# Low parts of the weight pieces of the first attention: split between VectorE and GpSimd, or on VectorE alone

## The chip, the cores and the metric

The kernel runs on all 8 cores of one Trainium2 chip, each core with its own two of the 16 sequences. The metric is the device time of the slowest core in microseconds (us). A profiled execution gives, for the slowest core, the busy time of each engine, a timeline, and what each wait ended on. Engines are called PE (TensorE), DVE (VectorE), ACT (ScalarE), POOL (GpSimd) and SP (SyncE, whose queue issues most DMAs).

## What is computed

The reference chains two blocks on x (16 x 128 x 256) and a context ctx of the same shape, here cut to what matters:

```python
# block 0: attention of x over itself, ctx injected; 16 heads of 64
h = Wqkv_i @ x[:, :, part_i] + Winj_i @ ctx[:, :, part_i]     # i = 0, 1: 128 positions each
q, k, v = split(h, 3)
prob = softmax((q + r_w_bias) . k * 64 ** -0.5)
x = layernorm_over_channels(Wo @ (prob . v) + bo + x)
# block 1: twice a cross attention over ctx, 16 heads of 128, then an MLP
for i in (1, 2):
    h = layer_norm(x)
    kh, vh = ctx @ wk_i + bk_i, ctx @ wv_i + bv_i              # plus one bias key and value
    x = x + softmax((h @ wq_i + bq_i) . kh / sqrt(128)) . vh @ wo_i + bo_i
x = x + gelu(layer_norm(x) @ w_fc1 + b_fc1) @ w_fc2 + b_fc2
```

## The kernel before

Every product with a weight is made from three matmuls (`three_pass`, lines 161 to 163). A float32 operand is cut into a high part, rounded to the engine's fast format, and a low part, the rest: high times low, low times high and high times high are added in PSUM. Activations are cut where they leave PSUM. Weights are cut in pieces of 128 partitions x 1024 columns, which SP loads into a ring of four raw slots (line 384). ACT makes the high part of all 1024 columns (line 520). The low part is raw minus high, and two engines share it: DVE takes the first columns (line 739) and POOL the rest (line 444).

How many columns DVE takes is said by `lo_dve`: 448 for most pieces (POOL 576), 640 for those of the two cross attentions (POOL 384), and all 1024 for those that are listed in `DVE_ALONE`. For a piece of that list POOL does nothing, and PE (`wait_split`) and SP (before it reuses a raw slot) wait for DVE's part alone.

```python
def lo_dve(piece):
    if piece in DVE_ALONE:
        return PIECE
    return LO_DVE_CROSS if piece in CROSS_PIECES else LO_DVE
```

The order of the work on each engine is written out by hand, in tables. `SPLIT_SELF` has an entry for each of the 8 pairs of heads of the first attention (pairs 0 to 7, two batches in each, called steps s = 2p and 2p + 1), with four lists of pieces: early, middle, late and last. `SPLIT_BRIDGE` has the five pieces that are cut in the stretch between the first attention and the first cross attention, called the bridge here. Piece names: v0 and qk are value and query/key weights of the first attention, wo0 its output weights, kv and qo the key/value and query/output weights of the cross attentions.

A pair of the first attention goes like this.

- PE (`scores0`, line 1046; `transposes0`, line 1056; `weighted0`, line 1071): scores of both batches into four banks; values of the pair before; projections of later pairs; then the transposes of the probabilities, in four groups: A of batch 0, B of batch 0, A of batch 1, B of batch 1 (A and B are the two heads of the pair); projections; the output product of the pair before.
- DVE: four row maxima (line 839), then the low parts left over from the pair before (its late and last pieces), then for batch 0 the reciprocals of the sums (line 847) and the scaling of probs A (line 851, two instructions), then the middle pieces, then the same for batch 1, then the low parts of the projections and the copies of the transposed probabilities (line 774).
- ACT: the exponentials (line 602), the high parts, and copies out of PSUM.
- POOL: for each batch the scaling of probs B (line 481), which waits until DVE has scaled probs A of that batch, and its share of the low parts, early and middle pieces ahead of the pair's two scalings, late and last pieces behind them.

In the bridge DVE makes the layer norms of the first block and of the next one. Its low parts stand between the steps of these norms: kv 0 4 and qo 0 0 ahead of the first, kv 0 5 between the statistics and the scaling of the rows (lines 780 to 791), kv 0 6 ahead of the scale and offset (line 797), kv 0 7 behind the low part of the normed rows (line 807), for which the first query projection on PE waits.

Of the kernel before, what the change touches and what calls it, by code (L numbers as in the profile page):

```python
# [46 lines left out]
HALVES = [("k", 0), ("q", 0), ("k", 1), ("q", 1)]  # L47
DIRECT = HALVES
SPLIT_AHEAD = [("v0", 0, 0)]
DVE_ALONE = [("v0", 0, 0), ("v0", 0, 1), ("kv", 1, 6)]  # L50

SPLIT_SELF = [([("v0", 0, 1)], [], [("qk", 2)], [("wo0",)]), ([], [("qk", 3)], [("v0", 1, 0)], []),
              ([], [("qk", 4)], [("v0", 1, 1)], []), ([], [("qk", 5)], [], []), ([], [("qk", 6)], [("qk", 7)], []),
              ([], [], [("kv", 0, 0)], []), ([], [("kv", 0, 1)], [("kv", 0, 2)], []), ([], [("kv", 0, 3)], [], [])]
SPLIT_BRIDGE = [("kv", 0, 4), ("qo", 0, 0), ("kv", 0, 5), ("kv", 0, 6), ("kv", 0, 7)]
# [3 lines left out]
               {1: [("qo", 1, 1)], 2: [("kv", 1, 7)], 3: [("qo", 1, 2)], 5: [("qo", 1, 3)], 6: [("mlp", 0)], 7: [("qo", 1, 4)],  # L59
                8: [("mlp", 1)], 9: [("qo", 1, 5)], 10: [("mlp", 2)], 11: [("qo", 1, 6)], 12: [("mlp", 3)], 13: [("qo", 1, 7)]}]  # L60
SPLIT_BETWEEN = [("kv", 1, 5), ("kv", 1, 6)]


def in_steps(split, steps):

    return [piece for step in range(steps) for piece in split.get(step, [])]
# [3 lines left out]
RING = SPLIT_AHEAD + [piece for parts in SPLIT_SELF for part in parts for piece in part] + SPLIT_BRIDGE  # L70
RING += in_steps(SPLIT_CROSS[0], STEPS) + SPLIT_BETWEEN + in_steps(SPLIT_CROSS[1], STEPS)
PIECES = DIRECT + RING
# [12 lines left out]
# [4 lines that stand above are left out]
# [3 lines left out]
def pooled(count):  # L92

    return sum(piece not in DVE_ALONE for piece in RING[:count])

# [76 lines left out]
def build(nc, d, out):  # L172
    with ExitStack() as ctx:
# [137 lines left out]
        def wait_split(eng, piece):  # L311

            eng.wait_ge(split_lo_dve, NUMBER[piece] + 1)
            if piece not in DVE_ALONE:
                eng.wait_ge(split_lo_pool, pooled(NUMBER[piece] + 1))
# [113 lines left out]
        def _(pool):  # L429
# [4 lines left out]
            def split(piece):  # L434

                if piece in DVE_ALONE:
                    return
                hi, lo = hi_lo(piece)
                cut = slice(columns(piece, lo_dve(piece)), columns(piece))
                if HI_ACT > LO_DVE:  # L440
                    pool.wait_ge(split_hi_act, NUMBER[piece] + 1)
                if HI_ACT < PIECE:
                    pool.wait_ge(split_hi_dve, NUMBER[piece] + 1)
                pool.tensor_tensor(lo[:, cut], raw_of(piece)[:, cut], hi[:, cut].bitcast(F32), ALU.subtract).then_inc(split_lo_pool, 1)  # L444
# [9 lines left out]
            def bias_k(ly):  # L454

                if ly:
                    pool.wait_ge(s_done, H * ly)
                for b in range(B):
                    pool.tensor_copy(k_sb[:, :, b, P:P + 1], param(ly, BIAS_K).rearrange("p (h o) -> p h o", o=1)).then_inc(bias_k_ready, 1)
# [32 lines left out]
            for ly in range(LAYERS):  # L492
# [4 lines left out]
                if ly == 0:  # L497
                    bias_k(1)
                    for piece in SPLIT_BETWEEN:
                        split(piece)  # L500
# [3 lines left out]
        def _(act):  # L504
# [8 lines left out]
            def split(piece):  # L513

                i = NUMBER[piece]
                act.wait_ge(raw_in[i % RAW_SLOTS], 16 * (i // RAW_SLOTS + 1))
                wait_slot(act, piece)
                hi, _ = hi_lo(piece)
                cut = slice(0, columns(piece, HI_ACT))
                act.activation(hi[:, cut], raw_of(piece)[:, cut], ACT.Copy).then_inc(split_hi_act, 1)  # L520

            def evac(job):

                n, (kind, *at) = JOB[job], job
                bank = bank_of(n)
                if kind == "V":
                    return
                act.wait_ge(proj_done, n + 1)
                if kind in ("q0", "k0"):
                    p = at[0]  # L530

                    wait(act, s0_done, 4 * (p - 1))
                    if kind == "q0":
                        act.activation(flat4(q0_hi[p % 2][:]), bank[:], ACT.Identity, bias=rwb[:, p:p + 1]).then_inc(q0_hi_ready, 1)
                    else:
                        act.activation(flat4(k0_hi[p % 2][:]), bank[:], ACT.Copy, scale=0.125).then_inc(k0_hi_ready, 1)
                elif kind == "v0":
                    half_, c, b = at
                    act.activation(v0_sb[:, b, c, 512 * half_:512 * half_ + 512], bank[:], ACT.Copy).then_inc(v0_ready, 1)
                elif kind == "K":  # L540
                    ly, j = at
                    if ly:

                        act.wait_ge(s_done, H * (ly - 1) + 2 * j + 2)
                    for i in range(2):
                        head = 2 * j + i
                        ins = act.activation(k_sb[:, head, :, 0:P], bank[:, 256 * i:256 * i + 256].rearrange("p (b t) -> p b t", b=B),  # L547
                                             ACT.Identity, bias=param(ly, BK, head, 1))
                    ins.then_inc(k_ready, 1)
                else:  # L550
                    ly, h = at
                    u = unit(ly, h)
                    wait(act, s_done, u - 1)
                    act.activation(flat(q_sb[h % 2]), bank[:, 0:256], ACT.Identity, bias=param(ly, BQ, h, 1),
                                   scale=SCALE).then_inc(q_ready, 1)
# [16 lines left out]
            def scale_offset(n):  # L572

                act.wait_ge(hT_done, KT * n + 2)
                for half, ready in ((hT_hi[:, 1], hT1_hi_ready), (hT[:, 1, :], hT1_ready)):
                    act.activation(half, TB[0][:, 0:256], ACT.Identity, bias=ln[:, 4 * n + 3:4 * n + 4],
                                   scale=ln[:, 4 * n + 1:4 * n + 2]).then_inc(ready, 1)
# [87 lines left out]
            for ly in range(LAYERS):  # L665
# [35 lines left out]
                if ly == 0:  # L701
                    evac(next(evac_next))
                    split(SPLIT_BETWEEN[0])
                scale_offset(ly + 1)
                if ly == 0:
                    evac(next(evac_next))
                    split(SPLIT_BETWEEN[1])
                for job in evac_next:
# [17 lines left out]
        def _(dve):  # L726
            def split(piece):

                i, (hi, lo) = NUMBER[piece], hi_lo(piece)
                if HI_ACT < PIECE:  # L730
                    dve.wait_ge(raw_in[i % RAW_SLOTS], 16 * (i // RAW_SLOTS + 1))
                    wait_slot(dve, piece)
                    cut = slice(columns(piece, HI_ACT), columns(piece))
                    dve.tensor_copy(hi[:, cut], raw_of(piece)[:, cut]).then_inc(split_hi_dve, 1)
                    if HI_ACT < LO_DVE:
                        dve.wait_ge(split_hi_dve, i + 1)
                dve.wait_ge(split_hi_act, i + 1)
                cut = slice(0, columns(piece, lo_dve(piece)))
                dve.tensor_tensor(lo[:, cut], raw_of(piece)[:, cut], hi[:, cut].bitcast(F32), ALU.subtract).then_inc(split_lo_dve, 1)  # L739
# [63 lines left out]
            def normed_low(n):  # L803

                dve.wait_ge(hT1_hi_ready, n + 1)
                dve.wait_ge(hT1_ready, n + 1)
                dve.tensor_tensor(hT_lo[:, 1], hT[:, 1, :], hT_hi[:, 1].bitcast(F32), ALU.subtract).then_inc(hT_lo_ready, 1)  # L807
# [115 lines left out]
            for ly in range(LAYERS):  # L923
# [28 lines left out]
                if ly == 0:  # L952
                    split(SPLIT_BETWEEN[0])
                normed_low(ly + 1)
                if ly == 0:
                    evac(next(evac_next))
                    split(SPLIT_BETWEEN[1])

# [381 lines left out]
```

## Time and profile before

| | |
|---|---|
| median of 3 runs | 250.22 us (249.94 to 251.35) |
| profiled execution, time | 250.05 us |
| its span on the slowest core (core 5) | 248.1 us |
| spans of the eight cores | 247.0 to 248.1 us |
| first attention, pairs 1 to 7 | about 25 to 98 us |
| bridge | about 98 to 120 us |
| two cross attentions and the MLP | about 120 to 248 us |

In a row of a timeline, the first number is the start in us from the start of the span, the second the time of the row in us, then engine, line and operation, what is written from what is read, and the shape; in brackets the idle time of the engine ahead of the row, and what ended it. Rows of PE overlap, since matmuls are pipelined: the spacing of their starts tells more than their length. A group "x4" is four instructions.

### The profile page before, as it was taken

The page shows a single profiled execution, that of the slowest core. Times are in us where ns is not written, and L with a number is a line of the kernel's source. Part 1 is how long each engine was busy: PE and PEld are TensorE (multiplying, and loading weights), DVE is VectorE, ACT ScalarE, POOL GpSimd, SP SyncE. Part 2 cuts the span into 40 slices and gives each one's busy share as a digit, 9 for nine tenths or more (in the row PEclk, how much of TensorE's full clock was granted, in tenths as well). Part 3 has the DMA queues.
Part 4 walks back from the last instruction along what each step waited for, and adds up shares of the span by engine and source line. Part 5 has one row for each costly group of instructions (what it writes and reads, how often), then busy time and mean ns, then how long its engine had stood idle before and what let it go on. Part 6 is the DMA issues. An engine that isn't in the chain of part 4 may idle for free.

```text
span 248.1 us, 5659 instructions; the slowest of 8 cores (247.0 to 248.1 us)
## 1 busy us (share of the span) xinstructions
PE 240.7 (97%) x1962; PEld 220.2 (89%) x1962; DVE 174.2 (70%) x378; ACT 187.6 (76%) x489; POOL 99.5 (40%) x107
## 2 busy tenths in 40 slices
PE   8999999999999999999899999999999999998895
PEld 8876887877978878889899999999999999997895
DVE  1268989497779987559576767967946798964641
ACT  3389988686979995657886888965798899965480
POOL 0003764452426555224563345642257456620100
PEclk9999999999999999999999999999999999999999
DMA  6983352327802404524583733553455266400001
GB/s 140 282 253 118 122 179 73 101 87 102 180 15 87 154 18 170 169 89 141 140 212 112 188 139 90 158 187 98 113 172 169 98 209 199 50 4 0 0 3 42
DMA packets 10075, 30.17 MB, mean 122 GB/s; under 512 B 1120, under 2 KB 2880, under 8 KB 10048
## 3 DMA queue, kind: packets, MB, share of 16 engines
q1 hardware_dynamic: 9616, 28.25, 38.9%
q10 hardware_dynamic: 432, 1.57, 3.3%
q8 instruction: 16, 0.26, 0.5%
q14 instruction: 11, 0.09, 0.2%
HBM read 29.54 MB, written 0.28 MB: 120 GB/s over the span
## 4 chain that ended last, share of the span: by engine, by line
PE 80%; DVE 8%; ACT 4%; DMA 4%; issue 2%; SPq 1%; POOL 1%; ACTq 0%; DVEq 0%; POOLq 0%
PE bank L161 16%; PE bank L163 15%; PE bank L162 15%; PE bank L1198 6%; PE bank L1116 5%; PE bank L1056 5%; PE bank L1071 5%; PE bank L1046 4%; DMA raw<-in_w 4%; PE bank L1107 3%; DVE short_lo L739 2%; ACT v_sb L677 1%; PE bank L1247 1%; PE bank L1253 1%; PE bank L1248 1%
## 5 line engine op out<-in xcount | busy, mean ns | idle before, releaser
L444 POOL TENSOR_TENSOR short_lo<-raw,short_hi 128x576 fp32r<-128x576 f32 (+1 forms) x27 | 35.6, 1320 | 39.1 <-ACT short_hi L520 38.9
L481 POOL TENSOR_TENSOR pB<-pB,rsumB 128x512 f32<-128x512 f32 x16 | 18.4, 1153 | 42.3 <-DVE pA L851 21.3
L520 ACT ACTIVATE short_hi<-raw 128x1024 fp32r<-128x1024 f32 x30 | 31.7, 1056 | 1.7 <-DMA raw<-in_w 1.7
L467 POOL TENSOR_TENSOR v_sb<-v_sb,c_rsum 128x256 f32<-128x256 f32 x32 | 19.5, 611 | 31.7 <-DVE c_rsum L823 31.7
L677 ACT ACTIVATE v_sb<-bank,c_nmax 128x129 f32<-128x129 f32 x64 | 23.0, 365 | 8.7 <-DVE c_nmax L932 8.2
L739 DVE TENSOR_TENSOR short_lo<-raw,short_hi 128x448 fp32r<-128x448 f32 (+2 forms) x30 | 25.3, 843 | 3.4 <-ACT short_hi L520 3.4
L444 POOL TENSOR_TENSOR long_lo<-raw,long_hi 128x384 fp32r<-128x384 f32 (+1 forms) x17 | 20.4, 1199 | 10.1 <-ACT long_hi L520 9.9
L161 PE MATMUL bank<-q0h,long_hi 128*128 128x256 f32 x64 | 20.7, 323 | 0.7 <-DVE q0h L807 0.6
L929 DVE COPY v_sb<-bank 128x256 f32<-128x256 f32 x32 | 13.6, 425 | 9.9 <-PE bank L1107 9.0
L1198 PE MATMUL bank<-k_sb,v_sb 128*128 128x129 f32 x128 | 19.9, 277 | 0.1
L547 ACT ACTIVATE k_sb<-bank,small 128x256 f32<-128x256 f32 x32 | 13.4, 471 | 8.3 <-PE bank L163 7.9
L671 ACT ACTIVATE av_hi<-bank,small 128x256 fp32r<-128x256 f32 x32 | 15.2, 476 | 5.8 <-PE bank L1116 4.7
L1116 PE MATMUL bank<-v_sb 128*128 128x128 f32 x128 | 19.5, 274 | 0.1
L161 PE MATMUL bank<-c_lo,short_hi 128*128 128x256 f32 x64 | 19.1, 298 | 0.0
L161 PE MATMUL bank<-long_lo,av_hi 128*128 128x256 f32 x64 | 18.3, 286 | 0.4 <-DVE av_lo L815 0.4
L161 PE MATMUL bank<-short_lo,c_hi 128*128 128x256 f32 x64 | 18.4, 287 | 0.3 <-ACT k_sb L547 0.3
L815 DVE SCALAR_TENSOR_TENSOR av_lo<-bank,small,av_hi 128x256 fp32r<-128x256 f32 x32 | 15.4, 480 | 4.3 <-ACT av_hi L671 3.8
L602 ACT ACTIVATE pA<-bank,nmaxA 128x256 f32<-128x256 f32 x32 | 14.9, 478 | 4.3 <-DVE nmaxA L839 4.2
L520 ACT ACTIVATE long_hi<-raw 128x1024 fp32r<-128x1024 f32 x17 | 18.0, 1060 | 0.0
L162 PE MATMUL bank<-q0h,long_lo 128*128 128x256 f32 x64 | 18.0, 281 | 0.0
L162 PE MATMUL bank<-c_hi,short_lo 128*128 128x256 f32 x64 | 18.0, 281 | 0.0
L163 PE MATMUL bank<-q0h,long_hi 128*128 128x256 f32 x64 | 18.0, 281 | 0.0
(166 smaller groups left out, 861.7 us busy)
## 6 DMA issues: line engine op xcount, KB each, us to landing
raw<-in_w SPq DMA_DIRECT2D x47, 512.0 KB, 4.5
v_sb<-in_w_halves SPq DMA_DIRECT2D x4, 256.0 KB, 7.2
v_sb<-shift_dram ACTq DMA_DIRECT2D x2, 512.0 KB, 5.9
u_raw<-in_out_biases SPq DMA_DIRECT2D x6, 128.0 KB, 9.3
shift<-shift_dram SPq DMA_DIRECT2D x1, 512.0 KB, 7.1
shift<-shift_dram ACTq DMA_DIRECT2D x1, 512.0 KB, 7.8
X<-in_x SPq DMA_DIRECT2D x1, 256.0 KB, 2.8
u_raw<-in_u SPq DMA_DIRECT2D x1, 256.0 KB, 6.2
```

Source lines behind the costliest of these rows:

```text
L161: pe.matmul(out, w_hi, m_lo, start=start, stop=False, skip_group_check=skip)
L162: pe.matmul(out, w_lo, m_hi, start=False, stop=False, skip_group_check=skip)
L163: return pe.matmul(out, w_hi, m_hi, start=False, stop=stop, skip_group_check=skip)
L444: pool.tensor_tensor(lo[:, cut], raw_of(piece)[:, cut], hi[:, cut].bitcast(F32), ALU.subtract).then_inc(split_lo_pool, 1)
L467: pool.tensor_tensor(cp[i][:, :, 0:P], cp[i][:, :, 0:P], factor, ALU.mult).then_inc(norm_done, 1)
L481: pool.tensor_tensor(probs[1][b][:], probs[1][b][:], factor, ALU.mult).then_inc(normB_done, 1)
L520: act.activation(hi[:, cut], raw_of(piece)[:, cut], ACT.Copy).then_inc(split_hi_act, 1)
L677: ins = act.activation(cp[u % 3][:, b, :], SB[u % 2][:, 256 * b:256 * b + P + 1], ACT.Exp, bias=c_nmax[:, u % 3, b:b + 1], accum_out=c_sum ...
L739: dve.tensor_tensor(lo[:, cut], raw_of(piece)[:, cut], hi[:, cut].bitcast(F32), ALU.subtract).then_inc(split_lo_dve, 1)
L815: dve.scalar_tensor_tensor(half_of(av_lo, u), weighted(u), param(ly, BIAS_V, h - 4, 1), half_of(av_hi, u).bitcast(F32), ALU.add, ALU.subtr ...
L1116: ins = pe.matmul(weighted(u)[:, P * b:P * b + P], v_sb[:, b, P * (h - 3):P * (h - 3) + P], cpT[u % 2][:, b, :], start=True, stop=True)
L1198: ins = pe.matmul(SB[u % 2][:, 256 * b:256 * b + P + 1], q_sb[u % 2][:, b, :], k_sb[:, h - 1, b, :], start=True, stop=True)
```

## The change

One table is changed. `DVE_ALONE` held three pieces (the two of the first attention's values that come first, and kv 1 6). It now holds these, all pieces of the first attention and all of the bridge: 18 more. For each of the 18 DVE makes the low part of all 1024 columns, and POOL's instruction goes. The pieces of the cross attentions and of the stretch between them are shared as before.

```diff
-DVE_ALONE = [("v0", 0, 0), ("v0", 0, 1), ("kv", 1, 6)]
 
 SPLIT_SELF = [([("v0", 0, 1)], [], [("qk", 2)], [("wo0",)]), ([], [("qk", 3)], [("v0", 1, 0)], []),
               ([], [("qk", 4)], [("v0", 1, 1)], []), ([], [("qk", 5)], [], []), ([], [("qk", 6)], [("qk", 7)], []),
               ([], [], [("kv", 0, 0)], []), ([], [("kv", 0, 1)], [("kv", 0, 2)], []), ([], [("kv", 0, 3)], [], [])]
 SPLIT_BRIDGE = [("kv", 0, 4), ("qo", 0, 0), ("kv", 0, 5), ("kv", 0, 6), ("kv", 0, 7)]
...
 SPLIT_BETWEEN = [("kv", 1, 5), ("kv", 1, 6)]
+DVE_ALONE = SPLIT_AHEAD + [piece for parts in SPLIT_SELF for part in parts for piece in part] + SPLIT_BRIDGE + [("kv", 1, 6)]
```

On DVE no instruction changes its place; the splits change their width. This is DVE's order in pair 3, from the maxima of batch 1 to the second scaling (rsum are the sums' reciprocals, pA0 probs A of batch 0; the first split is of v0 1 1, left by pair 2, the second of qk 5):

```order
 L839 TENSOR_REDUCE nmaxA<-bank4 128x2
 L839 TENSOR_REDUCE nmaxB<-bank5 128x2
-L739 TENSOR_TENSOR short_lo1<-raw3,short_hi1 128x448
-L847 RECIPROCAL rsumA<-sumsA 128x2
-L847 RECIPROCAL rsumB<-sumsB 128x2
-L851 TENSOR_SCALAR pA0<-pA0,rsumA 128x256 x2
-L739 TENSOR_TENSOR short_lo2<-raw0,short_hi2 128x448
+L739 TENSOR_TENSOR short_lo1<-raw3,short_hi1 128x1024
+L847 RECIPROCAL rsumA<-sumsA 128x2
+L847 RECIPROCAL rsumB<-sumsB 128x2
+L851 TENSOR_SCALAR pA0<-pA0,rsumA 128x256 x2
+L739 TENSOR_TENSOR short_lo2<-raw0,short_hi2 128x1024
```

Only the two widths differ; the reciprocals and the scaling between them stand where they were.

On POOL the splits go and the scalings of probs B (pB0 of batch 0, pB1 of batch 1) follow each other. This is POOL's order in pairs 2 and 3:

```order
 L486 TENSOR_TENSOR v_sb<-v_sb 32x128
-L444 TENSOR_TENSOR short_lo0<-raw2,short_hi0 128x576
 L481 TENSOR_TENSOR pB0<-pB0,rsumB 128x512
 L481 TENSOR_TENSOR pB1<-pB1,rsumB 128x512
-L444 TENSOR_TENSOR short_lo1<-raw3,short_hi1 128x576
 L459 COPY k_sb<-small 128x16 x2
-L444 TENSOR_TENSOR short_lo2<-raw0,short_hi2 128x576
 L481 TENSOR_TENSOR pB0<-pB0,rsumB 128x512
 L481 TENSOR_TENSOR pB1<-pB1,rsumB 128x512
```

Behind the first attention POOL has nothing to do until it adds a bias to the normed rows. DVE's order in the bridge, from the norm's statistics to the low part of the normed rows, has the two wider splits of kv 0 5 and kv 0 6:

```order
-L739 TENSOR_TENSOR short_lo0<-raw1,short_hi0 128x448
+L739 TENSOR_TENSOR short_lo0<-raw1,short_hi0 128x1024
 L788 RECIPROCAL rstd<-std 128x2
 L791 TENSOR_SCALAR pTA0<-X,mv,rstd 128x256 x2
 L764 TENSOR_TENSOR v_sb<-bank1,v0_sb 128x2x256
-L739 TENSOR_TENSOR short_lo1<-raw2,short_hi1 128x448
+L739 TENSOR_TENSOR short_lo1<-raw2,short_hi1 128x1024
 L797 TENSOR_SCALAR q0h0<-bank5,small 128x256
 L797 TENSOR_SCALAR pTB0<-bank5,small 128x256
```

Both stand where they stood, each ahead of a step of the norm.

## Rows read from the trace of the kernel before

**Rows 1.** The page: busy us, share of the span, instructions of three engines.
```profile
PE 240.7 (97%) x1962; PEld 220.2 (89%) x1962; DVE 174.2 (70%) x378; ACT 187.6 (76%) x489; POOL 99.5 (40%) x107
```
**Rows 2.** Timeline of PE: pair 3, then the last group of pairs 4 and 5.
```profile
53.27 0.40 PE L161 MATMUL bank<-short_lo,z_hi 128*128 128x512 f32 x1
...
55.10 0.60 PE L1056 MATMUL bank<-small,pB 128*128 128x128 f32 x4
55.53 0.60 PE L1056 MATMUL bank<-small,pA 128*128 128x128 f32 x4
56.07 0.66 PE L1056 MATMUL bank<-small,pB 128*128 128x128 f32 x4
...
66.54 0.60 PE L1056 MATMUL bank<-small,pB 128*128 128x128 f32 x4
...
77.11 0.66 PE L1056 MATMUL bank<-small,pB 128*128 128x128 f32 x4
```
**Rows 3.** Timeline of POOL: end of pair 0, pair 3, the last of pair 4.
```profile
24.72 1.42 POOL L444 TENSOR_TENSOR short_lo<-raw,short_hi 128x576 fp32r<-128x576 f32 x1
...
53.13 1.29 POOL L481 TENSOR_TENSOR pB<-pB,rsumB 128x512 f32<-128x512 f32 x1 [2.46 <-DVE pA L851]
54.98 1.04 POOL L481 TENSOR_TENSOR pB<-pB,rsumB 128x512 f32<-128x512 f32 x1 [0.56 <-DVE pA L851]
...
65.16 1.04 POOL L481 TENSOR_TENSOR pB<-pB,rsumB 128x512 f32<-128x512 f32 x1 [0.56 <-DVE pA L851]
```
**Rows 4.** Timeline of DVE: the two splits and the two scalings of pair 3.
```profile
51.65 0.61 DVE L739 TENSOR_TENSOR short_lo<-raw,short_hi 128x448 fp32r<-128x448 f32 x1
...
52.37 0.62 DVE L851 TENSOR_SCALAR pA<-pA,rsumA 128x256 f32<-128x256 f32 x2
52.90 0.62 DVE L739 TENSOR_TENSOR short_lo<-raw,short_hi 128x448 fp32r<-128x448 f32 x1
...
53.84 1.00 DVE L851 TENSOR_SCALAR pA<-pA,rsumA 128x256 f32<-128x256 f32 x2
```
**Rows 5.** Groups by line and shape, DVE: busy us, mean ns | idle us before them.
```profile
L739 DVE TENSOR_TENSOR short_lo<-raw,short_hi 128x1024 fp32r<-128x1024 f32 x3 | 3.7, 1218 | 1.9 <-ACT short_hi L520 1.9
```
**Rows 6.** Timeline of DVE: splits of qk 2 and wo0, then pair 4's second reciprocals.
```profile
24.96 1.66 DVE L739 TENSOR_TENSOR short_lo<-raw,short_hi 128x448 fp32r<-128x448 f32 x1
...
28.93 0.81 DVE L739 TENSOR_TENSOR long_lo<-raw,long_hi 128x448 fp32r<-128x448 f32 x1
...
64.31 0.17 DVE L847 RECIPROCAL rsumB<-sumsB 128x2 f32<-128x2 f32 x1 [0.54 <-ACT pB L602]
```
**Rows 7.** Timeline of DVE in the bridge, from the split of kv 0 5 on.
```profile
111.24 0.59 DVE L739 TENSOR_TENSOR short_lo<-raw,short_hi 128x448 fp32r<-128x448 f32 x1
112.10 0.17 DVE L788 RECIPROCAL rstd<-std 128x2 f32<-128x2 f32 x1 [0.27 <-ACT std L570]
...
113.56 1.44 DVE L739 TENSOR_TENSOR short_lo<-raw,short_hi 128x448 fp32r<-128x448 f32 x1
...
116.89 1.49 DVE L807 TENSOR_TENSOR q0h<-pTB,q0h 128x256 fp32r<-128x256 f32 x1
```
**Rows 8.** Timeline of POOL in the bridge: its share of kv 0 7.
```profile
116.68 1.42 POOL L444 TENSOR_TENSOR short_lo<-raw,short_hi 128x576 fp32r<-128x576 f32 x1 [2.16 <-ACT short_hi L520]
```
**Rows 9.** Timeline of PE: the first query projection, second half.
```profile
118.43 0.39 PE L161 MATMUL bank<-q0h,long_hi 128*128 128x256 f32 x1 [0.61 <-DVE q0h L807]
```
**Rows 10.** Waits up to 125 us: us in total, times, longest us.
```profile
ACT short_hi L520 <- DMA raw<-in_w: 1.7, 1, 1.7
```

## The prediction

> **What bounds the kernel now.** I read the page's busy shares first, then the timelines of PE, POOL and DVE through one pair of the first attention, then the stretch between the two attentions, and last the waits on weight loads. PE is busy for 240.7 of 248.1 us, DVE for 174.2 and POOL for 99.5 [rows 1]. From the shares alone one would say that DVE has 74 us to spare and that nothing it is given could matter. The stage says otherwise. In each pair p of the first attention (pairs 0 to 7) a chain runs around the loop: PE's scores, the maxima on DVE, the low part left behind by the pair before (a split of 128x448), the scaling of probs A of batch 0, one more split, the scaling of probs A of batch 1, then probs B of batch 1 on POOL, then PE's last group of transposes, which I call B1. In pair 3 the groups ahead of B1 start 0.43 us apart, and B1 starts 0.54 us after its neighbour, at 56.07 [rows 2]. That is 0.05 us after POOL ended probs B of batch 1 (54.98 + 1.04 = 56.02) [rows 3]. So B1 already waits for POOL, by some 0.1 us, and what is added ahead of it on DVE is added to PE.
>
> **What the change does there.** 18 pieces lose their POOL split and get a DVE split of 1024 columns in place of 448. PE, ACT and SP keep every instruction in its place. A split of 448 columns takes 0.61 us when POOL is quiet [rows 4], one of 1024 takes 1.22 us (the mean of three) [rows 5]: 0.61 us more for each. Of the 18, 12 lie on the chain above: two in each of pairs 1, 2, 3, 6 and 7, one in pairs 4 and 5. One (qk 2) ends pair 0, five lie in the bridge.
>
> *Pair 3, step by step.* The second split started at 52.90 and would end by 53.51 [rows 4]; with two splits longer by 0.61 each it ends at 54.73. Probs B of batch 0 may start on POOL once probs A of batch 0 is scaled. Before, that was at 53.13, in the middle of the second split, and took 1.29 us where the next took 1.04 [rows 3]: it lost about what was left of the split. I read this as POOL being held until the two-input operation of DVE is over. Now it can start at 53.74, is held until 54.7 and ends about 55.65, where it ended at 54.42 before. The scaling of probs A of batch 1 was itself lengthened, 1.00 us where the same two instructions took 0.62 a little earlier [rows 4]; it ended 0.42 us after POOL was done. So it ends about 56.06 in place of 54.84, probs B of batch 1 follows 1.22 us later, and B1 too. Each longer split is passed on in full: 2 x 0.61 = 1.22 us.
>
> *The other pairs.* Pairs 2, 6 and 7 repeat pair 3, each with both splits: four pairs give 4.88 us. Pair 5 has one split on the chain, and its B1 at 77.11 is late as well [rows 2]: 0.61. In pair 4, with one split, POOL was done at 65.16 + 1.04 = 66.20 [rows 3] and B1 started at 66.54 [rows 2]. Less the 0.05 us from end to start seen in pair 3 that leaves 0.29 us of slack, so 0.61 - 0.29 = 0.32. Pair 1 gains something too. The split of qk 2 in front of its maxima took 1.66 us [rows 6], because POOL was at work on the same piece from 24.72 for 1.42 us [rows 3]; alone the 1024 columns take 1.22, 0.44 less. The maxima behind it need PE's scores as well, which are not earlier, so the gain lies between 0 and 0.44; I take 0.2. Then wo0 goes from 0.81 [rows 6] to 1.22, 0.41 more, and qk 3 adds 0.61: pair 1 gives 0.41 + 0.61 - 0.2 = 0.82. The loop's sum is 4.88 + 0.61 + 0.32 + 0.82 = 6.63 us.
>
> *What stays covered.* The nearest reader of a longer split that is not on this chain is the value projection of pair 3. Its piece was split from 51.65 on [rows 4], so it will be ready at 52.87 in place of 52.26, and PE reads it at 53.27 [rows 2]: 0.4 us of cover are left. Raw slots come free up to 1.2 us later. ACT waited for a raw piece once before 125 us, for the first one [rows 10], so later loads have room, and no queue on SP meets another order. POOL's 18 splits give back nothing by themselves: POOL was idle for 148.6 of 248.1 us [rows 1], and its next work waits for DVE.
>
> *The bridge.* Two terms. The split of kv 0 5 at 111.24 took 0.59 [rows 7] and gets 0.63 longer. Behind it the rows' reciprocal had idled 0.27 for ACT [rows 7], so it moves by 0.36 at most. PE needs that piece at about the same time. I take 0.3 us, with 0 and 0.6 as bounds. Against this, the low part of the normed rows (116.89, 128x256) took 1.49 us [rows 7] while POOL worked on kv 0 7 from 116.68 for 1.42 us [rows 8], and PE sat idle for 0.61 us until it came [rows 9]. With POOL quiet that idle time goes: -0.61. The split of kv 0 6 at 113.56 goes from 1.44 [rows 7] to 1.22, which only pays for part of what kv 0 5 put in front of it. The bridge gives -0.3.
>
> *The sum.* 6.63 - 0.3 = 6.3 us on the profiled execution's 250.05 us (span 248.1 and 1.95 around it): 256.35. That execution is 0.17 us under the median of the three runs, 250.22, so the figure for a median is 256.4 us, 2.5% slower.
>
> *A rule that speaks the other way.* POOL and DVE do stand in each other's way here: the splits at 24.96 and 113.56 took 1.66 and 1.44 us in place of 0.61 [rows 6, 7]. The Trainium skill, Perfetto Trace Analysis, Optimizing Scalar/DVE Operations, says that GpSimd and VectorE share an SBUF read port, so that handing work from the one to the other might not help. By that rule taking the work back costs nothing; by the rows it does where the two did not overlap. Of the 12 chain splits only wo0's (0.81) and that of qk 2, ahead of pair 1's chain, show an overlap with a POOL split; those of pair 3 took 0.61 [rows 4], with POOL's part done long before.
>
> **The rivals.**
> *1. POOL isn't held by a long DVE split; slower, but by half.* Then only DVE's own order delays probs A of batch 1. In pair 3 it would start at 53.84 + 1.22 = 55.06, take 0.62 and end at 55.68: 0.84 later in place of 1.22. Pair 4's second scaling waited 0.54 us for ACT [rows 6], so there the longer split would cost nothing, and I put pairs 1 and 5 at nothing as well. 4 x 0.84 = 3.4, less 0.6 in the bridge: 2.8 us, 252.9. For it: POOL's 1.29 us could also be two engines sharing a port at lower speed. Against it: the loss of 0.25 us is close to what was left of the split and no more.
> *2. The shared port was the price, and it is gone; faster.* The place is pair 1 and the bridge: qk 2 gives back 0.44 us, kv 0 6 0.22, the normed rows' low part 0.61. It decides if PE's B1 has room for 1.2 us in each pair, so that none of the 12 splits reaches it: -1.3 us, and up to -2.5 if the full lengthening (1.05, 0.83 and 0.61) was on the path: 247.7 to 249.0. Against it: B1 starts within 0.05 us of POOL's end [rows 2, 3].
> *3. No change that can be measured.* Spans on POOL are rough; if probs B really ended 1 us sooner than shown, the loop would have that slack and 250 us would stay. Against it: where POOL ended 0.29 us earlier, in pair 4, B1 started on its own time, as a true end would have it.
>
> **How the numbers follow.** A measurement of this kernel can tell about 0.5%, or 1.25 us, from no change. The forecast gets 0.70. Rival 1 gets 0.16, since one row's 0.25 us carries the hold. Rival 2 gets 0.06 and rival 3 0.05. What lies above 258 gets 0.03: all 12 splits in full (7.3 us) and the bridge without its gain (0.3) make 257.8. Slower is 0.70 + 0.16 + 0.03 = 0.89. The range reaches from rival 1's 252.8 to 258.0.
>
> **What would show it.** In the new profile DVE should show 18 more rows of 1024 columns at about 1.22 us and POOL no split between 23 and about 120 us. Right: in pairs 2, 3, 6 and 7 B1 starts about 1.7 us after its neighbour or the groups before it share that wait, PE's idle time there names POOL's probs B, and the second scaling of probs A ends 0.4 us after POOL's first probs B. The bridge's last low part should take about 0.4 us. Wrong: probs B of batch 0 running at 1.04 us across a DVE split (rival 1), pairs as long as before (rivals 2 and 3), or PE waiting for a split of a piece, which I hold to be covered by 0.4 us.

## The result and the profile after

The change makes the kernel slower: the ratio to the kernel before is 1.0229 (95% interval 1.0176 to 1.0282), and the profiled execution takes 256.06 us in place of 250.05, its span 254.1 in place of 248.1. Two of the four runs, 268.33 and 268.0 us, had cores with a lower granted clock and are left out of the ratio. The forecast was 256.4 us, in a range of 252.8 to 258.0.

The page's busy line of the changed kernel answers to [rows 1]:

```profile
PE 242.2 (95%) x1962; PEld 220.1 (87%) x1962; DVE 183.3 (72%) x378; ACT 188.2 (74%) x489; POOL 78.3 (31%) x89
```

POOL lost 18 instructions and 21 us of busy time, DVE gained 9 us and no instruction, PE has the same 1962 matmuls. DVE is still idle for 71 us, and yet the kernel is 6 us longer. The timelines of pair 3 show why. First POOL, as in [rows 3]:

```profile
55.43 1.88 POOL L481 TENSOR_TENSOR pB<-pB,rsumB 128x512 f32<-128x512 f32 x1 [9.39 <-DVE pA L851]
57.87 1.04 POOL L481 TENSOR_TENSOR pB<-pB,rsumB 128x512 f32<-128x512 f32 x1 [0.56 <-DVE pA L851]
```

DVE of the same pair, as in [rows 4]:

```profile
53.34 1.21 DVE L739 TENSOR_TENSOR short_lo<-raw,short_hi 128x1024 fp32r<-128x1024 f32 x1
...
54.66 0.62 DVE L851 TENSOR_SCALAR pA<-pA,rsumA 128x256 f32<-128x256 f32 x2
55.20 1.22 DVE L739 TENSOR_TENSOR short_lo<-raw,short_hi 128x1024 fp32r<-128x1024 f32 x1
...
56.52 1.20 DVE L851 TENSOR_SCALAR pA<-pA,rsumA 128x256 f32<-128x256 f32 x2
```

And PE's last three groups of transposes, as in [rows 2]:

```profile
57.37 0.66 PE L1056 MATMUL bank<-small,pB 128*128 128x128 f32 x4 [0.41 <-POOL pB L481]
57.86 0.60 PE L1056 MATMUL bank<-small,pA 128*128 128x128 f32 x4
58.97 0.66 PE L1056 MATMUL bank<-small,pB 128*128 128x128 f32 x4 [0.51 <-POOL pB L481]
```

The second split runs from 55.20 to 56.4. POOL starts probs B of batch 0 at 55.43 and needs 1.88 us, 0.84 more than for batch 1: nearly the time for which the split was still running. DVE's second scaling (1.20 us for what takes 0.62 alone) ends 0.41 us after POOL's first one (57.72 and 57.31), POOL goes on to batch 1, and B1 starts at 58.97, 0.06 us after POOL's end. The two groups of probs B now leave PE idle by 0.41 and 0.51 us.

The waits of PE say the same for all pairs. From the waits of the changed kernel between 25 and 105 us (us in total, times, longest):

```profile
PEld bank L1056 <- POOL pB L481: 7.9, 12, 0.7
PE bank L1056 <- POOL pB L481: 5.0, 12, 0.5
```

The first line is the weight load of the transposes, which waits ahead of the matmul: 7.9 us in 12 waits. In the kernel before, between 25 and 98 us, the same two lines have 1.2 us in 6 waits and 0.5 us in one.

The bridge is a little shorter. DVE from the split of kv 0 5 on, as in [rows 7]:

```profile
117.63 1.19 DVE L739 TENSOR_TENSOR short_lo<-raw,short_hi 128x1024 fp32r<-128x1024 f32 x1
118.74 0.16 DVE L788 RECIPROCAL rstd<-std 128x2 f32<-128x2 f32 x1
...
120.19 1.21 DVE L739 TENSOR_TENSOR short_lo<-raw,short_hi 128x1024 fp32r<-128x1024 f32 x1
...
123.29 0.42 DVE L807 TENSOR_TENSOR q0h<-pTB,q0h 128x256 fp32r<-128x256 f32 x1
```

The low part of the normed rows takes 0.42 us in place of 1.49. PE around it, as in [rows 9] (first the row ahead of the key projection that needs kv 0 5, and that projection's first row; then the last matmul of the first query projection, and the value projection that follows it):

```profile
118.52 0.28 PE L163 MATMUL bank<-short_hi,c_hi 128*128 128x256 f32 x1
118.88 0.39 PE L161 MATMUL bank<-c_lo,short_hi 128*128 128x256 f32 x1
...
124.24 0.28 PE L163 MATMUL bank<-q0h,long_hi 128*128 128x256 f32 x1
124.84 0.36 PE L161 MATMUL bank<-short_lo,c_hi 128*128 128x256 f32 x1 [0.31 <-DVE short_lo L739]
```

The query projection no longer waits. What follows waits 0.31 us, and the row names a split; but the split that ends at that time is of kv 0 7, and this projection reads kv 0 6, done at 121.4. It needs the bank that ACT copies out, and that copy is the later event. (With kv 0 6 and kv 0 7 alone on DVE, in a run below, the row at this place names ACT's copy, and starts 0.06 us before the split of kv 0 7 is over.) In the timeline of ACT the copy ends at 124.69:

```profile
123.85 0.84 ACT L547 ACTIVATE k_sb<-bank,small 128x256 f32<-128x256 f32 x2 [0.55 <-PE bank L163]
```

To compare stages, I take from PE's timeline the first row of scores of each pair (line 1046), the first row of the values after pair 7 (line 1071) and the first row of scores of the cross attention (line 1198). Each number is the distance of two such starts, in us:

| kernel | pair 1 | 2 | 3 | 4 | 5 | 6 | 7 | sum | bridge |
|---|---|---|---|---|---|---|---|---|---|
| before | 10.88 | 11.95 | 10.56 | 10.42 | 9.19 | 9.13 | 10.54 | 72.67 | 22.24 |
| changed | 11.75 | 13.15 | 11.77 | 10.80 | 9.79 | 10.33 | 11.73 | 79.32 | 21.98 |
| longer by | 0.87 | 1.20 | 1.21 | 0.38 | 0.60 | 1.20 | 1.19 | 6.65 | -0.26 |

From the first scores of the cross attention to the end both take 127.8 us (248.1 - 120.31 and 254.1 - 126.32). The start up to pair 1 is 25.40 and 25.02 us; it differs from core to core and run to run by such amounts (25.0 to 26.1 in the profiles of this study). 6.65 - 0.26 - 0.38 = 6.0 us is the whole difference of the spans.

### The profile page after: what moved, and what is told of

Read it like the earlier page. It is cut to its first block, busy times and chain, and to the rows that moved or that the text cites. A ratio compares the mean times of both kernels' runs of the same rounds, so it can differ in the third digit from the quotient of the medians.

```text
span 254.1 us, 5620 instructions; the slowest of 8 cores (253.4 to 254.1 us)
## 1 busy us (share of the span) xinstructions
PE 242.2 (95%) x1962; PEld 220.1 (87%) x1962; DVE 183.3 (72%) x378; ACT 188.2 (74%) x489; POOL 78.3 (31%) x89
## 4 chain that ended last, share of the span: by engine, by line
PE 60%; DVE 22%; ACT 6%; issue 4%; POOL 4%; DMA 3%; SPq 0%; DVEq 0%; POOLq 0%; ACTq 0%
PE bank L161 12%; PE bank L163 11%; PE bank L162 11%; DVE short_lo L739 6%; PE bank L1198 5%; PE bank L1116 5%; DVE pA L851 3%; POOL pB L481 3%; DVE nmaxA L839 3%; DVE nmaxB L839 3%; DMA u_raw<-in_u 3%; PE bank L1046 3%; PE bank L1107 3%; PE bank L980 2%; PE bank L1056 2%
## 5 line engine op out<-in xcount | busy, mean ns | idle before, releaser
L481 POOL TENSOR_TENSOR pB<-pB,rsumB 128x512 f32<-128x512 f32 x16 | 22.0, 1377 | 77.8 <-DVE pA L851 57.1
L739 DVE TENSOR_TENSOR short_lo<-raw,short_hi 128x1024 fp32r<-128x1024 f32 (+2 forms) x30 | 33.6, 1120 | 3.1 <-ACT short_hi L520 3.1
L444 POOL TENSOR_TENSOR long_lo<-raw,long_hi 128x384 fp32r<-128x384 f32 x15 | 17.8, 1187 | 8.6 <-ACT long_hi L520 8.4
L163 PE MATMUL bank<-c_hi,short_hi 128*128 128x256 f32 x64 | 17.9, 280 | 0.0
```

What stands on the lines that cost most here:

```text
L163: return pe.matmul(out, w_hi, m_hi, start=False, stop=stop, skip_group_check=skip)
L481: pool.tensor_tensor(probs[1][b][:], probs[1][b][:], factor, ALU.mult).then_inc(normB_done, 1)
```

## The experiments

**The bridge alone.** Only the five pieces of the bridge go to DVE.

```diff
-DVE_ALONE = [("v0", 0, 0), ("v0", 0, 1), ("kv", 1, 6)]
...
+DVE_ALONE = [("v0", 0, 0), ("v0", 0, 1), ("kv", 1, 6)] + SPLIT_BRIDGE
```

> The kernel before, with only the five pieces of the bridge made on DVE alone. Theory (the loop of the first attention carries the loss, the bridge gives a little back): the seven pairs keep the lengths of before (10.9, 12.0, 10.6, 10.4, 9.2, 9.1 and 10.5 us from scores to scores), the bridge gets 0.3 us shorter, 249.8 to 250.1 us. Rival (each wider split costs the same wherever it stands): 5 x 0.61 = 3 us slower, 253.3. Rival (GpSimd's splits were in DVE's way): 1 to 2.5 us faster, 247.7 to 249.

Measured: ratio 0.9976 (0.9956 to 0.9997). The pairs sum to 72.70 us, the bridge takes 22.01, 0.23 less than before. Five wider splits in this stage cost nothing in sum, so a price per split, whatever its place, is out; and the relief is not of the size of the second rival.

**The first attention alone.** The complement, with the bridge shared.

```diff
+DVE_ALONE = [("v0", 0, 0), ("v0", 0, 1), ("kv", 1, 6)] + [piece for parts in SPLIT_SELF for part in parts for piece in part]
```

> The kernel before, with only the 13 pieces of the first attention on DVE alone, the bridge shared as before. Theory: the pairs get 0.87, 1.20, 1.21, 0.38, 0.60, 1.20 and 1.19 us longer as in the changed kernel, 6.6 us in all, the bridge stays as before: 256.5 to 257. Rival (cost per split): 13/18 of the loss of 6 us, 254.5.

Measured: 257.32 us in one run. The start was long on this core (26.14), so the stages are the better measure: pairs of 11.76, 13.14, 11.77, 10.80, 9.79, 10.33 and 11.74, in sum 79.33, 6.66 more than before, and a bridge of 22.19. The two parts of the change add up: the loss is all in the pairs.

**The middle split behind the second scaling.** This tests the hold. DVE's own path to the second scaling gets shorter, but the split now meets the other scaling of POOL.

```diff
                 norm0(2 * p)
-                for piece in middle:
-                    split(piece)
...
                 norm0(2 * p + 1)
+                for piece in middle:
+                    split(piece)
                 evac(inner[0])
```

> The changed kernel, with each middle split moved behind the second scaling of probs A. DVE's own chain to that scaling is then 1.14 us shorter in six pairs. Theory (GpSimd is held while DVE runs an operation with two SBUF inputs): the split now starts before GpSimd's second scaling can, so that one takes some 1.9 us in place of 1.04 and the first one 1.04 in place of 1.9; what is won is lost again, 255.6 to 256.6 us. Rival (GpSimd is not held, only DVE's order counts): probs A of batch 1 are ready 0.9 to 1.1 us sooner in six pairs, 5 to 6 us faster than the changed kernel, 250 to 251. Rival (GpSimd starts first and DVE waits): the same, about 251.

Measured: 256.82 us, ratio 1.0240 (1.0214 to 1.0266), nothing won over the change: the pairs sum to 79.56 us. The time on POOL moved from one scaling to the other, as its timeline of pair 3 shows:

```profile
55.77 1.04 POOL L481 TENSOR_TENSOR pB<-pB,rsumB 128x512 f32<-128x512 f32 x1 [9.38 <-DVE rsumA L847]
57.37 1.89 POOL L481 TENSOR_TENSOR pB<-pB,rsumB 128x512 f32<-128x512 f32 x1 [0.56 <-DVE pA L851]
```

DVE beside it:

```profile
55.88 1.35 DVE L851 TENSOR_SCALAR pA<-pA,rsumA 128x256 f32<-128x256 f32 x2
57.15 1.21 DVE L739 TENSOR_TENSOR short_lo<-raw,short_hi 128x1024 fp32r<-128x1024 f32 x1
```

The instruction of 1.04 us is the one without a split beside it, the one of 1.89 the one that started 0.22 us behind a split. And the scaling on DVE that came 0.11 us behind POOL's start took 1.35 us in place of 0.62. So the engine that comes second is held for most of the rest of the other's instruction: POOL by 0.85 us of the 0.99 that the split still ran, DVE by 0.73 of the 0.93 that POOL still ran. The Trainium skill, SBUF — State Buffer, section "SBUF: two separate sides", has this as an exclusive lock on a pair of ports that VectorE and GpSimd share, taken also by a VectorE operation with two SBUF inputs when GpSimd's operation reads SBUF. The rows of 1.04 and 1.89 us agree with it.

**The late splits at the end of their own pair.** DVE does all the work of the change, but the late pieces of pairs 1 to 6 are split ahead of the next maxima, where DVE idled in pairs 2 to 4.

```diff
-                for piece in late if p == 0 else []:
+                for piece in late:
                     split(piece)
-                behind = late + last if p else last
+                behind = last
```

> The changed kernel, with each late split made at the end of its own pair, ahead of the next maxima, where DVE idled 1.5 us in pairs 2 to 4, in place of behind the next maxima. DVE does the same work. Theory (only splits on the chain from the maxima to the second scaling count): pairs 2, 3, 5 and 7 come back to within 0.2 us of before; pair 1 (wo0 and a middle split) and pair 4 (a middle split) stay 0.9 and 0.4 us longer; in pair 6 the split pushes the maxima by 0.65. In all 2.0 us of the 6.65 remain: 251.3 to 252.3 us. Rival (DVE's load, or pieces that come late to PE, sets the time): 255.5 to 256.5.

Measured: 252.19 us, ratio 1.0050 (1.0031 to 1.0069). The pairs take 11.76, 12.16, 10.80, 10.78, 9.03, 9.69 and 10.77 us: 0.88, 0.21, 0.24, 0.36, -0.16, 0.56 and 0.23 more than before, 2.32 in sum where 2.0 was expected. With the bridge that is 2.06 us by the stages of the profiled core, more than the 1.25 us of the ratio; why the two differ was not looked into. DVE is busy for 182.6 us, as in the change (183.3), so its load is not what cost 6 us; the place of the splits on the chain is. In DVE's timeline at the end of pair 4 the split of 1.21 us fills what was idle time:

```profile
69.89 1.21 DVE L739 TENSOR_TENSOR short_lo<-raw,short_hi 128x1024 fp32r<-128x1024 f32 x1
71.51 0.69 DVE L753 SCALAR_TENSOR_TENSOR k0l<-bank,k0h 128x512 fp32r<-128x512 f32 x1 [0.41 <-ACT k0h L536]
72.49 0.69 DVE L839 TENSOR_REDUCE nmaxA<-bank 128x2 f32<-128x512 f32 x1 [0.29 <-PE bank L1046]
```

**Half of the way.**

```diff
-LO_DVE = 448
+LO_DVE = 736
```

> The kernel before, with the shared splits of the first attention and the bridge at 736 columns on DVE and 288 on GpSimd, half of the way to the change (one piece between the cross attentions goes with them). Theory (each column added ahead of the last transposes reaches PE from the first one on, save 0.29 us of slack in pair 4): 0.305 us for each of the 12 splits of the chain, about 3.2 us in the loop and 0 to -0.3 in the bridge, 2.8 to 3.3 us slower than before. Rival (a cover that is used up first): under 1.5 us slower. Rival (the loss comes from DVE alone doing a piece, whatever its width): no change.

Measured: ratio 1.0087 (1.0059 to 1.0115), 2.2 us, under the 2.8 to 3.3 that were expected. The loop went as expected: 0.28, 0.59, 0.62, 0.08, 0.31, 0.61 and 0.58 us longer, 3.07 in sum, and no cover but pair 4's was used up first. The bridge missed: it got 0.68 us shorter (21.56), more than with all 1024 columns. At this width the key projection of kv 0 5 starts 0.11 us after the row before it, and the low part of the normed rows takes 0.41 us, since it started 0.13 us ahead of POOL's share of kv 0 7 (288 columns, 0.95 us): neither cost shows.

**Less on DVE.**

```diff
-LO_DVE = 448
+LO_DVE = 288
```

> The kernel before, with 288 columns on DVE and 736 on GpSimd. Theory (before the change PE waits only 0.1 us for its last transposes of a pair, and runs back to back behind them): shortening DVE's chain by 0.17 us a split wins at most 0.1 us a pair, while GpSimd's splits of 1.8 us hold DVE longer in pair 1 and in the bridge: within 0.7 us of before, either way. Rival (a straight line through both sides): 1.8 us faster.

Measured: ratio 0.9999 (0.9982 to 1.0016). Pairs 2, 3, 5, 6 and 7 win 0.13 to 0.18 us each and pair 4 nothing: behind the waits of about 0.15 us PE has no more to give. Pair 1 loses 0.56, as POOL's longer splits hold DVE's: that of qk 2 in front of the maxima, which start 0.18 us later in the pair, and that of wo0 behind them (1.34 us in place of 0.81). DVE's split of 288 columns (0.45 us alone in the same profile) and the one of POOL:

```profile
25.62 1.84 DVE L739 TENSOR_TENSOR short_lo<-raw,short_hi 128x288 fp32r<-128x288 f32 x1
...
31.76 0.45 DVE L739 TENSOR_TENSOR short_lo<-raw,short_hi 128x288 fp32r<-128x288 f32 x1
```

```profile
25.38 1.76 POOL L444 TENSOR_TENSOR short_lo<-raw,short_hi 128x736 fp32r<-128x736 f32 x1
```

**Three pieces on DVE.** Only those whose POOL split held DVE on PE's path.

```diff
+DVE_ALONE = [("v0", 0, 0), ("v0", 0, 1), ("kv", 1, 6)] + [("qk", 2), ("kv", 0, 6), ("kv", 0, 7)]
```

> The kernel before, with qk 2, kv 0 6 and kv 0 7 alone on DVE: the pieces whose splits on GpSimd held DVE. kv 0 5 stays shared. Theory: pair 1 about 0.1 us shorter and the bridge 0.3 to 0.6 shorter: 0.4 to 0.7 us faster than before. Rival (nothing of this is on PE's path): no change.

Measured: ratio 0.9946 (0.9926 to 0.9966), 1.35 us faster. Pair 1 takes 10.57 us, 0.31 less: its maxima start 0.14 us earlier in the pair, and the split of wo0, which now starts as POOL's last split ends, takes 0.61 us in place of 0.81. The other pairs stay within 0.02. The bridge takes 21.56, 0.68 less. By the stages that is 1.0 us, more than the 0.4 to 0.7 expected, and within the interval of the measured gain.

**The late splits of pairs 1, 2, 4 and 6 in idle time as well.**

```diff
+DVE_ALONE = [("v0", 0, 0), ("v0", 0, 1), ("kv", 1, 6)] + [("qk", 2), ("v0", 1, 0), ("v0", 1, 1), ("qk", 7), ("kv", 0, 2), ("kv", 0, 6), ("kv", 0, 7)]
...
-                for piece in late if p == 0 else []:
+                now = [piece for piece in late if piece in DVE_ALONE]
+                for piece in now:
                     split(piece)
-                behind = late + last if p else last
+                behind = [piece for piece in late if piece not in now] + last
```

> As the run with three pieces, and the late pieces of pairs 1, 2, 4 and 6 alone on DVE as well, at the end of their own pair, where DVE idled, in place of behind the next maxima. Middle pieces stay shared. Theory: the chain of pairs 2, 3, 5 and 7 loses 0.53 us, of which PE can use the 0.1 us that it waited at its last transposes: 0.3 us on top of the run with three pieces, 0.7 to 1.1 us faster than before. Rival (late splits of 1.22 us do not fit into the idle time): slower than the run with three pieces.

Measured: ratio 0.9919 (0.9898 to 0.9940), 248.62 us against 250.57: faster than both kernels. The pairs take 10.58, 11.80, 10.42, 10.42, 9.03, 9.14 and 10.36 us, 0.92 less in sum, the bridge 21.57. The stages say 1.6 us, again more than expected; of that the loop's 0.64 over the run with three pieces was put at 0.3. In pair 3 PE's transposes now follow each other without a wait (the line numbers are one higher here):

```profile
55.17 0.60 PE L1057 MATMUL bank<-small,pB 128*128 128x128 f32 x4
55.60 0.60 PE L1057 MATMUL bank<-small,pA 128*128 128x128 f32 x4
56.04 0.60 PE L1057 MATMUL bank<-small,pB 128*128 128x128 f32 x4
```

## Why the prediction came out

- **The chain and its terms.** The forecast of the loop was 6.63 us and it measured 6.65: 1.22 against 1.19 to 1.21 in pairs 2, 3, 6 and 7, 0.61 against 0.60 in pair 5, 0.32 against 0.38 in pair 4, 0.82 against 0.87 in pair 1. Two of its terms were a little off. Pair 4 had 0.23 us of slack in place of 0.29. In pair 1 the gain at the maxima, taken as 0.2 from a span of 0 to 0.44, was 0.14, because the maxima then waited for PE's scores; with it the sum is 0.88. That these splits alone are the cause is shown by the two halves of the change, by the half dose (3.07 us) and by the late splits moved off the chain, which took 4.3 us back with the same work on DVE.
- **The hold.** It was read from one row, 1.29 against 1.04 us. At twice the width the row is 1.88, and moving the split moved the hold to the other scaling. This settles rival 1: without the hold pair 3 would have been 0.84 us longer, not 1.21.
- **The bridge.** -0.3 was forecast, and it measured -0.26. That it came so near is in part luck, since two things were not forecast. PE met a new wait of 0.31 us for ACT's copy; even so, the stretch around the query projection, from the last row ahead of it to the first row behind it, went from 2.03 to 1.31 us: 0.72 less, where 0.61 was forecast. And the wider splits cost more than the one term of 0.3. With kv 0 6 and kv 0 7 alone the bridge wins 0.68, with all five 0.23: kv 0 4, qo 0 0 and kv 0 5 cost 0.45 together. They were not tried one by one, but PE's timeline shows two places. The key projection that needs kv 0 5 starts 0.36 us after the row before it, where it was 0.13 before. The matmuls of the first norm's variance (line 1175) start 0.42 us after the row before them in place of 0.29: the split of qo 0 0, which stands ahead of that norm's centring on DVE and was put at nothing, used up the 0.17 us that DVE had idled there.
- **Rival 2**, the port freed, is true in its place: pair 1 and the bridge win 0.31 and 0.68 us when only the three splits in the way go. It decides nothing for the change, since the other pairs have no room.
- **Rival 3** is out: the pairs had no hidden slack beyond pair 4's 0.23 us.
- **The cover of 0.4 us** at the value projection of pair 3 held: the split ended at 54.55 and PE read it at 54.97, and in that stage PE's waits name POOL's probs B, no split.
- **The size against the median** was off by 0.3 us at most: 256.06 and 256.38 were measured, for 256.4. The profiled execution's start was 0.38 us shorter on its slowest core, which no step forecast.

## What to carry to other kernels

An engine with a quarter of its time idle can still sit on the path: look for the loop's chain (here scores, maxima, scalings, transposes) and ask of each instruction on the other engines whether it stands ahead of a link of that chain in its own queue, or in idle time behind it. A split of work between VectorE and GpSimd should be judged piece by piece: shared where GpSimd runs its part early and VectorE is on the chain, on VectorE alone where the two would run at the same time and where VectorE idles. That mix beat both uniform settings here (248.6 us against 250.6 and 256).

## What was not expected of the hardware

- The two engines hold each other in both directions and for most of the rest of an instruction: 1.04 us on POOL became 1.88 beside a split of 1.22, 0.62 on DVE became 1.35 beside 1.04 on POOL, and a split of 0.45 became 1.84 beside 1.76 on POOL.
- A wider share did not cost more everywhere: 736 columns in the bridge gave 0.68 us, 1024 gave 0.26, 448 nothing and 288 cost 0.30.
